# In layer 0's attention, GpSimd's division of a pair's outputs moves ahead of the sums of rotated queries and keys

### Which function is being tuned?

```python
def rotate_half(x):
    x1 = x[..., 0::2]
    x2 = x[..., 1::2]
    return jnp.stack((-x2, x1), axis=-1).reshape(x.shape)

def apply_cached_rotary_emb(freqs, t):
    return t * freqs[0] + rotate_half(t) * freqs[1]
```

### What was edited?

In GpSimd's program of layer 0's attention the test for the division and its call stand before the sums of the rotated queries and keys, where they stood at the end of the tick. No instruction is added or removed, and the other engines' programs are as they were.

```diff
                         if (q := a.pair_at(g, 2 + u)) is not None:
                             wait(pool, q_done, 2 * q + u - 1)
                             a.pool_normalise(pool, 2 * q + u, xn[:, u, :])
+                    if (q := a.pair_at(g, DONE + 13)) is not None:
+                        a.pool_divide(pool, q)
                     if (q := a.pair_at(g, 14)) is not None:
                         pool.wait_ge(k_taken, 2 * q + 2)
                         wait(pool, a.low_ready, q)
...
                         nc.gpsimd.tensor_tensor(parts[:, :, 2, :, :], r[:, :, :, :], parts[:, :, 1, :, :],
                                                 ALU.subtract).then_inc(a.low_ready, 1)
-                    if (q := a.pair_at(g, DONE + 13)) is not None:
-                        a.pool_divide(pool, q)
```

### What does the profiler show before the change?

How to read it: one execution, slowest core, us unless ns; L and a number is a source line. 1 busy time by engine, 2 the same in 40 slices (tenths; PEclk the granted TensorE clock), 3 DMA queues, 4 the chain that set the end, 5 groups by cost and what they waited for, 6 DMA issues and landing times. The chain is left out here.

```text
span 2900.0 us, 46072 instructions
## 1 busy us (share of the span) xinstructions
PE 2294.4 (79%) x14565; PEld 1674.1 (58%) x14574; DVE 1834.8 (63%) x3772; ACT 1523.9 (53%) x3393; POOL 1504.3 (52%) x1491
## 2 busy tenths in 40 slices
PE   4888243967888467499549999976999995999998
PEld 2333021536645333288337777765888884788886
DVE  4777385646435345255558888865888875666565
ACT  0667283652120046344258888865888874344443
POOL 5542103520000244177148888864888882788883
PEclk9999665897999779789769999987999997899999
DMA  5232102533040324233120000011000000233333
GB/s 133 62 88 68 53 0 61 147 122 123 4 180 0 73 59 97 65 91 94 54 79 1 0 0 0 0 38 48 5 5 5 4 1 19 89 112 113 114 114 87
DMA packets 120310, 174.61 MB, mean 60 GB/s; under 512 B 25693, under 2 KB 79869, under 8 KB 117071
## 3 DMA queue, kind: packets, MB, share of 16 engines
q1 hardware_dynamic: 119567, 171.97, 20.6%
q10 hardware_dynamic: 576, 0.52, 0.1%
HBM read 122.45 MB, written 11.48 MB: 46 GB/s over the span
## 5 line engine op out<-in xcount | busy, mean ns | idle before, releaser
L483 DVE TENSOR_REDUCE a_mraw<-a_first_ps 128x4 f32<-128x1024 f32 (+1 forms) x256 | 310.4, 1221 | 149.3 <-PE a_first_ps L334 148.7
L391 ACT ACTIVATE a_et<-a_second_ps 128x1024 f32<-128x1024 f32 x256 | 262.4, 1025 | 160.8 <-PE a_second_ps L352 158.6
L2868 POOL TENSOR_SCALAR a3o_raw<-a3o_raw,a3o_mu,a3o_dev 128x128 f32<-128x128 f32 x320 | 305.4, 968 | 4.8 <-issue 4.8
L2868 POOL TENSOR_SCALAR a3x_raw<-a3x_raw,a3x_mu,a3x_dev 128x128 f32<-128x128 f32 x320 | 284.5, 903 | 4.8 <-issue 4.8
L1696 DVE TENSOR_TENSOR f3e_hidden_low<-f3e_hidden,f3e_hidden_high 128x512 fp32r<-128x512 f32 x96 | 116.9, 1218 | 125.4 <-ACT f3e_hidden_high L1649 125.0
L1560 POOL TENSOR_TENSOR f3e_product<-f3e_silu,f3e_up 128x512 f32<-128x512 f32 x96 | 143.7, 1500 | 72.5 <-PE f3e_u_ps L1576 45.5
L369 PE MATMUL a_o_ps<-a_et,a_vt 128*32 128x256 f32 x2048 | 167.7, 400 | 7.4 <-ACT a_osb L421 6.1
L352 PE MATMUL a_second_ps<-a_qs,a_ks 64*128 64x256 bf16 (+2 forms) x896 | 118.3, 299 | 63.5 <-ACT a_et L391 55.1
L334 PE MATMUL a_first_ps<-a_ks,a_qs 64*128 64x256 bf16 (+2 forms) x1280 | 123.2, 267 | 19.4 <-DMA a_ks<-a_parts 10.3
L352 PEld LDWEIGHTS a_second_ps<-a_qs,a_ks 64*128 64x128 bf16 (+1 forms) x896 | 42.1, 96 | 163.6 <-ACT a_et L391 128.7
L1642 ACT ACTIVATE f3e_silu<-f3e_g_ps 128x512 f32<-128x512 f32 x96 | 57.5, 598 | 144.1 <-PE f3e_g_ps L1576 137.0
(11 more groups left out here) (550 smaller groups left out, 6860.9 us busy)
## 6 DMA issues: line engine op xcount, KB each, us to landing
f_w<-in_f_w SPq DMA_DIRECT2D x16, 1216.0 KB, 8.3
a_qs<-a_parts SPq DMA_DIRECT2D x144, 128.0 KB, 2.4
f_raw<-in_f_w SPq DMA_DIRECT2D x60, 256.0 KB, 3.2
a_ks<-a_parts SPq DMA_DIRECT2D x96, 128.0 KB, 2.4
f3e_spread<-f3e_shares SPq DMA_DIRECT2D x64, 192.0 KB, 3.0
f2e_spread<-f2e_shares SPq DMA_DIRECT2D x36, 256.0 KB, 3.3
f3e_spread<-f3e_shares SPq DMA_DIRECT2D x64, 128.0 KB, 3.2
f_raw<-in_f_w SPq DMA_DIRECT2D x60, 128.0 KB, 3.4
```

The source lines that it names most:

```text
L391: self.nc.scalar.activation(self.et[:, g % self.WAVES_HELD, :, :], self.second_ps[:, :, :], ACT.Exp, scale=self.scale).then_inc(self.e_rea ...
L483: v.tensor_reduce(out, self.first_ps[:, g % 2, :, :].rearrange("p u (c n) -> p u c n", n=N), AX.X, ALU.max).then_inc(self.max_taken, 1)
L2868: mm = nc.gpsimd.tensor_scalar(head, head, mu[:, h:h + 1], dev[:, h:h + 1], ALU.subtract, ALU.mult)
```

### How fast was the old version?

| | |
|---|---|
| time, median of 3 runs | 2902.39 us (2901.89 to 2903.9) |
| profiled execution, its own time | 2901.81 us |
| its span | 2900.0 us |
| layer 0's attention, all ticks | up to about 327 us of the span |
| busy from 130 to 260 us: TensorE, VectorE, ScalarE, GpSimd | 105.35, 93.18, 86.38, 56.42 us |
| granted TensorE clock in that stretch | 0.96 |

### What happened to the run time?

The edit hardly moved the run time (-0.2%).

| | before | after |
|---|---|---|
| median of 20 runs | 2902.51 us (2898.41 to 2907.23) | 2896.66 us (2892.09 to 2901.48) |
| ratio | | 0.998, 95% interval 0.9973 to 0.9986 |
| span of the profiled execution | 2900.0 us | 2894.1 us |
| granted TensorE clock, whole span | 0.896 | 0.897 |
| start of the first projection of the values (L727) after 130 us | 132.75 us | 131.69 us |

The kernel became 5.85 us faster, with an interval of 4.1 to 7.8 us (the ratio's bounds times 2902.5).

What follows compares the result with a forecast made beforehand. It took layer 0's TensorE-ScalarE attention loop, held once a pair by the projection's wait for GpSimd's division, as the bound; 4.4 us from four waits plus 0.6 for the clock gave 5.0 us: 2897.4 us, range 2893.0 to 2901.5.

Steps and rivals of the forecast that it cites:

- What releases the projection after the change: Layer 0's attention: output projection would wait for ScalarE's copy alone, 1.24 us less per pair, minus 0.1 to 0.2 us.
- When the reciprocals land: Ahead of GpSimd's division: landing assumed 2.7 us after issue, as for the gathered outputs' load; division from 163.0 to 164.3.
- The delay of the sums: GpSimd's sums come about 1.7 us later, near 169.0, still ahead of ScalarE's cast at about 170.1; delay hidden.
- feared late landing: Reciprocals land about 5 us later, holding back GpSimd's sums and ScalarE; 2 to 3 us a pair, about 2912 us; slower 0.07.
- The clock: Projection slowed by lower clock after the wait: shorter wait may spare up to some 1.4 us over four pairs; 0.6 entered.
- Only four divisions, and the rest shifts: Four of eight divisions share a tick with sums, 4 x 1.1 = 4.4 us; tail and later stages simply shift.

### Why was the prediction right?

The prediction was 2897.4 us with a range of 2893.0 to 2901.5; 2896.66 us was measured. It gave 0.61 to a change within 0.2% and 0.32 to more; the measured gain, 5.85 us or 0.20%, lies on that border (5.8 us), and its interval, 4.1 to 7.8 us, on both sides of it.

**The main cause.** Once a pair, TensorE's output projection waited for GpSimd's division, which stood behind the sums in GpSimd's program, and ScalarE's exponentials waited for TensorE. Before, the projection waited 2.15 us and the exponential behind it sat idle at least 2.85 us; with the division ahead of the sums these are 0.96 and 1.67 us, 1.18 us less in each of four pairs, 4.7 us. With 1.54 us that a lower clock had added behind the waits, the exponentials sat idle 6.26 us less, and the layer became 6.53 us shorter. Before, the division began only as the sums ended (135.75 us against their 133.44 + 2.36 = 135.80), though the last issue of its reciprocals had ended at 129.24 us, 6.5 us earlier. The Trainium skill, page "PSUM — Partial Sum Buffer", section "Engine vs sequencer instructions", states that GpSimd's queue is strict FIFO. The trace agrees: the division stood ready behind the sums and did not pass them. That this wait is the cause is shown from both sides. With the division done twice in the old order, the wait grew by 1.21 us, the exponential's idle time at full clock by 1.22, and the kernel took 2913.4 us against 2902.5; done twice in the new order, both stayed as they were (0.97 and 1.67 us), and it took 2899.0 us. With GpSimd's program left alone and the projection moved a tick later, the kernel took 2890.1 us.

**What releases the projection after the change.** It was said that the copy of the values would, and that the gain would be 1.24 us a pair, less 0.1 to 0.2 us for waits still to be passed. Right: the copy ends at 134.72 us (134.14 + 0.58) in the first pair and the projection starts at 134.93, 0.20 to 0.21 us behind the copy in all four pairs and again in all four with the division done twice ahead of the sums. The view names no releaser there (`issue`). The gain was 1.18 us and not 1.1, since most of the 0.1 to 0.2 us taken off had been paid before as well: the projection then started 0.15 us behind the division's end.

**When the reciprocals land.** Taken as 2.7 us after the last issue, from another load; the division in fact began 1.83 us after it in the second pair. The error did no harm, since there were 3 us to spare. The Trainium skill, page "DMA: Bandwidth & Descriptors", section "Anatomy of one DMA — SWDGE (gpsimd) path", gives a fixed cost of about 2 us for a DMA that GpSimd issues. These loads are issued by SyncE, not on that path, so the 1.67 to 1.94 us measured over the four pairs decide.

**The delay of the sums.** Said to be about 1.7 us and hidden. Hidden it was; measured against the projection of the values in the same pair, the sums came 1.5 us later in the first pair (131.44 against 131.69, where it was 131.00 against 132.75) and 0.9 us in the second, and ScalarE's cast never waited for them. How little was left is seen where the division ran twice ahead of the sums: then the cast waited 0.36 us in the first pair, and the layer grew by 1.0 us. The feared late landing, with a cost of 2 to 3 us a pair, did not come up and was not tried.

**The clock.** 0.6 us were put in for it, from one slow projection. This term was mis-sized for the execution that was profiled: there it was 1.54 us, and 1.89 and 0.34 us in two further profiles of the kernel before, 1.26 us in the mean. By these three the likeliest sum was 4.7 + 1.3 = 6.0 us and not 5.0; the median gain of 5.85 us is too uncertain to tell the two apart. That TensorE's clock and not something else made up this part is shown by the kernel in which a needless matmul fills the wait: the granted clock stays at 1.00, every projection takes 1.12 us, and the four idle times are equal (2.79 to 2.80 us). Its time, 2901.0 us against 2902.5, does not stand clear of noise.

**Only four divisions, and the rest shifts.** Right within what can be read: from the first projection of the values that shares a tick with a moved division to the layer's end 6.53 us went, and the differences outside it, 1.06 us gained ahead of it and 1.7 us lost behind the layer, are of the size by which profiles of the same kernel differ (in three profiles of the kernel before, its first projection of the values began at 132.75, 131.84 and 132.45 us, and the stages behind the layer took 2568.7, 2570.4 and 2570.2 us).

### What carries over to other kernels?

An engine that works its list in order and has little to do can still set the pace, if a short instruction that a loop waits for stands behind longer ones that nobody needs yet: look for a wait of the pacing engine that ends on an engine which was busy with something else just before. Then ask what the waiter would wait for next; that second release, here the copy 1.24 us earlier, bounds what the wait itself can give back, 1.18 us a pair here. Moving the consumer is the other way out: a tick later the projection's wait fell into ScalarE's own work, and 12.4 us were gained in place of 5.85.

### What was not expected of the hardware?

TensorE's clock after these short waits: with TensorE's wait at 0.62 to 1.01 us ahead of the projection, or of the needless matmul before it, none of 16 projections was slow (four kernels, 1.10 to 1.12 us each). At 2.15 us, 5 of 12 were (1.15 to 2.05 us); at 3.36 us, 3 of 4 (1.41 to 2.04 us). Where a projection escaped, the fall could still come just behind it: in stretches of 2 us the granted clock fell after 7 of the 12 waits of 2.15 us and after all 4 of 3.36 us. It fell once after a wait of 1.37 us too, in the first pair of the kernel with the division twice ahead of the sums, and nowhere else between 130 and 250 us in the eight profiles. In the third pair of the kernel before the clock granted from 200.5 to 203.0 us is 0.50, the lower level of 1.2 GHz, in the changed kernel 1.00, the level of 2.4 GHz:

```profile
200.50:203.00 2.50, 2.44 (x8) 0.84 (x10) 0.35 (x1) 0.00 (x0) 0.77 (x4) 0.50 0.00 0
```

```profile
195.60:197.00 1.40, 1.33 (x8) 0.58 (x10) 0.19 (x1) 0.00 (x0) 1.32 (x3) 1.00 0.00 0
```

(One stretch of the kernel before, one of the kernel after: the stretch, its length, busy us of TensorE, its weight load, VectorE, ScalarE and GpSimd with counts, the granted clock, the DMA share and GB/s.) A wait so costs more than its length, by an amount that changes from one execution to the next: 0.34 to 1.89 us of ScalarE's idle time on top of the four waits of 2.15 us.
